# A decoder on one core: when GpSimd waits for the sums of the expert stage

## The edit

GpSimd's waits in the loop that issues the stores. `f_yo` stands at `2 * u + 2` when group `u` is summed. Before, GpSimd waited once for two groups, (2, 3), (4, 5), (6, 7) and (8, 9), and for single groups 1, 10 and 11. After, it waits for each group. Group 0 is as it was, half by half.

```diff
             for u in range(GROUPS):
                 k = u % RING
                 for t in range(2):
-                    if u == 0:
-                        pool.wait_ge(f_yo, t + 1)
-                    elif t == 0 and u in (1, GROUPS - 2, GROUPS - 1):
-                        pool.wait_ge(f_yo, 2 * u + 2)
-                    elif t == 0 and u % 2 == 0:
-                        pool.wait_ge(f_yo, 2 * u + 4)
+                    if u == 0 or t == 0:
+                        pool.wait_ge(f_yo, t + 1 if u == 0 else 2 * u + 2)
                     to = sIN[:, u % HELD, t, ID:ID + 1].bitcast(U32)
                     pool.indirect_dma_start(out_rows[:, :], bass.IndirectOffsetOnAxis(ap=to, axis=0), sY[:, k, t, :], None,
                                             bounds_check=B * S - 1, oob_is_err=False).then_inc(s_stored[k], 16)
```

## What the kernel has to compute

```python
def _L1_ffn_ref(x, weight, scale, expert_masks, router_w):
    logits = jnp.einsum('bsd,ed->bse', x, router_w)
    probs = jax.nn.softmax(logits, axis=-1)
    top1_w = jnp.max(probs, axis=-1)
    top1_idx = jnp.argmax(probs, axis=-1)
    w_q = jnp.clip(jnp.round(weight / THRESH), -1.0, 1.0)
    w_scaled = w_q * scale[:, None]
    def body(out, inputs):
        e_idx, mask_e = inputs
        y = jnp.einsum('bsi,oi->bso', x, w_scaled * mask_e)
        sel = (top1_idx == e_idx)[..., None]
        out = jnp.where(sel, y * top1_w[..., None], out)
        return (out, None)
...
x = x + _L1_ffn_ref(_layernorm(x, axis=-1), ...)
```

## The kernel as it stood

| what | before |
|---|---|
| time, median of 3 (lowest to highest) | 1112.02 us (1111.69 to 1112.18) |
| the profiled execution | 1111.59 us |
| its span in the profile | 1109.8 us |
| granted TensorE clock, share of full speed | 0.962 |
| GpSimd's stores, L1466 | 24 in 24.8 us, 1031 ns each |
| first and last start of a store | 1061.3 us, 1103.8 us |
| GpSimd idle before stores, until VectorE's L1116 / L1123 | 15.3 us / 12.0 us |
| SyncE waiting for stores before a load (L1217) | 20.9 us, 3 times |

### Its profile

How to read it: one execution, slowest core, us unless ns; L and a number is a source line. 1 busy time by engine, 2 the same in 40 slices (tenths; PEclk the granted TensorE clock), 3 DMA queues, 4 the chain that set the end, 5 groups by cost and what they waited for, 6 DMA issues and landing times.

```text
span 1109.8 us, 21113 instructions
## 1 busy us (share of the span) xinstructions
PE 986.9 (89%) x5879; PEld 676.3 (61%) x5887; DVE 824.2 (74%) x2520; ACT 687.3 (62%) x2310; POOL 321.6 (29%) x528
## 2 busy tenths in 40 slices
PE   7888896899999979899999999999999999968284
PEld 5674454566666545666767667677666677746242
DVE  5778875778888779778878787788788787751474
ACT  2678884777676747565675576556756756641372
POOL 3344322222222373213222222332222322201435
PEclk8789999999999999899999999999999999989698
DMA  9801001221212003000000000000000000000821
GB/s 275 298 1 39 1 0 40 76 59 57 57 57 57 21 8 123 1 15 1 1 15 1 16 2 1 15 1 1 16 0 5 10 0 15 1 1 20 270 82 50
DMA packets 36379, 47.45 MB, mean 43 GB/s; under 512 B 4659, under 2 KB 27067, under 8 KB 36032
## 3 DMA queue, kind: packets, MB, share of 16 engines
q1 hardware_dynamic: 34048, 42.04, 12.7%
q0 software_dynamic: 1920, 4.23, 1.1%
q10 hardware_dynamic: 320, 0.15, 0.1%
HBM read 31.65 MB, written 12.66 MB: 40 GB/s over the span
## 4 chain that ended last, share of the span: by engine, by line
PE 48%; ACT 5%; issue 2%; DMA 1%; DVE 1%; POOL 1%; ACTq 0%; SPq 0%; another core or an unknown queue 0%; DVEq 0%; POOLq 0%
PE PS L1923 41%; PE PS L2324 3%; PE PS L2304 2%; DMA EW<-experts_dram 1%; ACT arena L1762 1%; ACT arena L1770 1%; POOL out_dram L1466 1%; PE PS L2177 1%; ACT arena L1881 1%; PE PS L2326 0%; PE PS L2532 0%; ACT causal L1794 0%; ACT early L1683 0%; ACT wq L1903 0%; PE PS L2369 0%
## 5 line engine op out<-in xcount | busy, mean ns | idle before, releaser
L1923 PE MATMUL PS<-early,arena 128*32 128x128 f32 (+6 forms) x920 | 113.4, 346 | 17.5 <-ACT arena L1514 6.5
L1346 POOL TENSOR_SCALAR small<-small 128x4 f32<-128x4 f32 x64 | 18.1, 282 | 382.7 <-ACT mask L1746 213.0
L1923 PE MATMUL PS<-wo,early 128*128 128x256 f32 (+1 forms) x608 | 121.5, 384 | 7.1 <-DVE sinT L916 6.4
L1923 PE MATMUL PS<-EW,arena 128*128 128x256 f32 (+7 forms) x512 | 117.6, 353 | 8.9 <-DVE small L865 7.5
L1923 PE MATMUL PS<-wq,EW 128*128 128x512 f32 x256 | 124.6, 610 | 0.3 <-DVE arena L834 0.3
L1762 ACT ACTIVATE arena<-arena,small 128x128 f32<-128x128 f32 (+3 forms) x256 | 119.8, 480 | 5.7 <-DVE small L870 5.7
L1923 PEld LDWEIGHTS PS<-wo,early 128*128 128x128 f32 (+1 forms) x608 | 101.6, 180 | 29.6 <-issue 8.3
L1753 ACT ACTIVATE arena<-PS 128x512 f32<-128x512 f32 x64 | 38.6, 603 | 121.3 <-PE PS L2304 121.3
L1923 PEld LDWEIGHTS PS<-EW,arena 128*128 128x128 f32 x512 | 84.9, 193 | 39.1 <-issue 32.3
L865 DVE CUSTOM_DVE_ANT_0 arena<-PS,kmask 128x128 f32<-128x128 f32 (+3 forms) x256 | 91.2, 387 | 22.5 <-PE PS L1923 18.6
L1923 PEld LDWEIGHTS PS<-early,arena 128*32 128x32 f32 (+4 forms) x928 | 58.4, 116 | 67.4 <-issue 26.0
(11 more groups left out here) (367 smaller groups left out, 2383.6 us busy)
## 6 DMA issues: line engine op xcount, KB each, us to landing
EW<-in_masksT_dram SPq DMA_DIRECT2D x32, 256.0 KB, 3.5
experts_dram<-EW SPq DMA_DIRECT2D x32, 128.0 KB, 3.3
EW<-experts_dram SPq DMA_DIRECT2D x4, 1024.0 KB
tokens_dram<-EW SPq DMA_DIRECT2D x1, 3120.0 KB, 12.7
arena<-tokens_dram SPq DMA_DIRECT2D x12, 260.0 KB, 5.4
X<-in_x_dram SPq DMA_DIRECT2D x8, 256.0 KB, 5.3
wq<-in_wq_dram SPq DMA_DIRECT2D x1, 2048.0 KB, 9.9
wo<-in_wo_dram SPq DMA_DIRECT2D x1, 2048.0 KB, 17.3
```

What stands on the lines that cost most here:

```text
L1923: return pe.matmul(dst, lhs, rhs, start=first, stop=last)
```

## Timing with the edit

Change in run time: -0.43%.

Over 20 runs each, the kernel takes 1110.34 us after the change (1104.48 to 1114.30) and 1113.57 us before (1110.80 to 1119.55): a ratio of 0.9957 (95% interval 0.9944 to 0.9970), a small gain that lies clear of the noise. The prediction had 1111.1 us and a gain of 0.93 us. The medians differ by 3.2 us, the means of the same runs by 4.1 us, and the ratio stands for 4.8 us of 1113.57 us.

What follows compares the result with a forecast made beforehand. The prediction took GpSimd, issuing the 24 row stores one after the other, to set the kernel's end. The last store starts 0.93 us earlier with the same landing: 1112.02 - 0.93 = 1111.1 us, range 1109.2 to 1112.6 us.

Steps and rivals of the forecast that it cites:

- faster by over 0.2%: Whole kernel: the outcome of a time below 1109.8 us, given a chance of 0.16.
- Only what this does to the last stores can move the end: Last 50 us: GpSimd, issuing 24 row stores in turn, sets the end; earlier issue of the last gains 0.93 us.
- the sum: Whole kernel: 1112.02 us less 0.93 us for the last store's earlier start, same landing behind it, gives 1111.1 us.
- The term that was counted: GpSimd's queue at the end: the last store, after group 11's sum, starts at 1102.91 instead of 1103.84, 0.93 us earlier.
- VectorE's 2.81 us idle before group 11: VectorE before group 11's scaling: wait of unknown cause, kept in the forecast; if the stores' traffic prolongs it, 1109.4 us.
- The case named for slower: Stores lengthen a wait of VectorE, ScalarE or TensorE by 2.81 us, to about 1113.9 us; slower by over 0.2%: 0.07.

## Looking back

### Why the prediction was wrong

The main cause of the gain: while GpSimd issues indirect stores, TensorE falls behind, and the new waits break up the long bursts of them. The old waits released four stores in a row, about 5 us of GpSimd's work, and TensorE's results then came up to 3.4 us later than the recorded ends of its matmuls (read from the semaphore that they raise), more than ScalarE's copies and VectorE's sums could absorb. The new waits release two at a time with a break of 0.9 us; TensorE is then at most 1.6 us late until the last group, and VectorE sums groups 1 to 8 in 22.97 us in place of 25.05 us, without a wait. With the stores of groups 4 to 7 left out, TensorE's results were at most 0.05 us late in groups 6 to 9, beside which no store ran. With pairs as before, but moved by one group, the late results moved by one group too, and the gain was gone (ratio to before 0.9996, 0.9963 to 1.0029).

The measured 1110.34 us lies in the predicted range of 1109.2 to 1112.6 us, but by luck: the range was counted from 1112.02 us, the median of three runs, and 20 runs of the kernel before gave 1113.57 us. A gain of 0.93 us, 0.08%, was forecast, and 0.43% was measured; "faster by over 0.2%" had a chance of 0.16.

Point by point:

- "Only what this does to the last stores can move the end" is the step that failed. It took the pace of TensorE, VectorE and ScalarE as independent of when GpSimd stores. From group 1's sum to group 10's, the stage is 30.33 us before and 26.85 us after, 3.5 us less, and the sum had no term for it. The waits for TensorE were in the trace of before: 1.85 and 1.51 us on ScalarE and 1.62 and 1.12 us on VectorE, all beside bursts of stores.
- The term that was counted, 0.93 us from a shorter queue behind group 11's sum, was right in size: from that sum to the last store it took 3.79 us before and 2.77 us after, 1.02 us less. But the distance from group 10's sum to group 11's was taken as fixed, and it grew by 1.45 us, from 4.51 to 5.96 us, since group 11's matmuls now ran beside six stores in a row. With only groups 8 and 9 paired as before, the stretch in all is 35.45 us against 35.59 us: the counted term, with what it does to group 11, is worth nothing.
- VectorE's 2.81 us idle before group 11, given as "remote", was left unexplained. It is TensorE's late result. The recorded ends of matmuls hid it; the Trainium skill (Perfetto Trace Analysis, "Summary: the profiler window per engine type") has the end of a TensorE instruction as an estimate, and the trace agrees: the semaphore rose 0.04 us after the recorded end beside no stores, and 4.85 us after it in group 11.
- The case named for slower, that the stores lengthen such a wait, did happen there: it grew from 2.81 to 4.26 us. The gain in the middle was larger.

The sum of the stage is 3.48 - 1.45 + 1.02 = 3.05 us less, up to rounding what the two profiles have from group 1's sum to the last store (38.63 and 35.59 us), and second profiles of both kernels give 38.45 and 35.56 us. The medians of 20 runs differ by 3.2 us. The measured ratio of 0.9957 stands for 4.8 us (3.3 to 6.2 us); a second set of runs gave 0.996 (0.9931 to 0.9988). If more than 3 us were won, the profiles do not show where, and no run settles it. Nor do stage and time agree to a microsecond elsewhere: with the pairs moved by one group, the profiled stage was 4.1 us longer than before (the granted clock was 0.50 in the last 5.1 us of its wait for group 11), and the ratio showed no loss. What GpSimd and TensorE share is also open: plain stores of the same bytes by SyncE, to a scratch tensor, left TensorE 0.05 us late at most, so it is not the bytes alone. Whether it is GpSimd's own work, its queue or the scattered rows, no run separates.

### What to carry to other kernels

An engine off the critical path can slow the one on it, as GpSimd did here: before grouping GpSimd's indirect DMAs, look at which matmuls they will run beside, and leave breaks between them where the consumers have slack. When an engine waits on "remote" or long after a matmul's recorded end, read when the semaphore rose. Earlier issue at the end of a kernel pays only if the work that it runs beside is not what the end still waits for.

### What the runs showed of the hardware

- Beside GpSimd's indirect stores TensorE's results come slowly at a granted clock of 1.00, full speed (2.4 GHz). In group 11 of the changed kernel the two halves of 16 matmuls end 2.95 us apart (semaphore at 1098.67 and 1101.62 us, the clock at 1.00 for all but the last 0.45 us), where it is 0.86 us with no store beside them (1079.92 and 1080.78 us in group 6 of the kernel without the middle stores). Where the clock fell 0.87 us before the end, the distance was the same, 2.94 us. The Trainium skill (SBUF — State Buffer, "SBUF: two separate sides") says that TensorE's ports never wait on anyone; by that rule the delay would not lie at TensorE's SBUF ports. No run here shows where it lies.
- The same 256 KB a group, stored by SyncE with plain DMAs, did not slow TensorE: its semaphore rose 0.04 to 0.05 us after the recorded end in groups 7 to 10.
- VectorE's casts, scalings and sums kept their durations beside the stores (0.69 us a sum with and without), and their semaphores rose at once.
